# Delta recurrence that stores straight into the big tile, and mixing weights spread over partitions in bf16 parts

## The diff under test

The recurrence writes its sum with VectorE directly into `O`, now ordered by sequence, then time; the store by DMA and `osum` go. The gate stage reads `O` in place; `otile` and its copies go. The weights are split into three bf16 parts, turned to rows by one bf16 matmul with an identity, copied to `turned` (96 rows of 128 tokens) by ScalarE, and spread by bf16 matmuls whose stationary operand, loaded once from memory (`spreads`, 96 x 32 x 128, 768 KB), picks the three rows of one weight column and sums them.

```diff
-                    pool.dma_start(O[:, bass.ds(n * CS * B, CS * B)],
-                                   osum[:, e, :, :].rearrange("p b c -> p (b c)")).then_inc(s_out[e], 16)
...
-                        nc.vector.tensor_tensor(osum[:, e, seqs[g], :], qpart[:, seqs[g], :], p_k[g][:, :, CS:2 * CS],
+                        at = O[:, :].rearrange("p (b t) -> p b t", t=S)[:, seqs[g], bass.ds(n * CS, CS)]
+                        nc.vector.tensor_tensor(at, qpart[:, seqs[g], :], p_k[g][:, :, CS:2 * CS],
                                                 ALU.add).then_inc(s_osum[g], 1)
...
+    PARTS, NS_ = 3, S // 128 * BRANCHES
-        ident, staps = sb("ident_g", [D, D]), sb("staps", [D, SHORT])
+        ident, staps = sb("ident_g", [D, D], BF16), sb("staps", [D, SHORT])
+        spreads = sb("spreads", [PARTS * NS_, NS_, D], BF16)
+        split, turned = sb("split", [128, PARTS, NS_], BF16), sb("turned", [PARTS * NS_, 128], BF16)
...
-                src = O[:, :].rearrange("p (n c) -> p n c", c=B * CS)[:, :, bass.ds(b * CS, CS)]
-                sp.dma_start(otile[:, e, :].rearrange("p (n c) -> p n c", c=CS), src).then_inc(s_o[e], 16)
...
             def spread(b, h):
-                pe.wait_ge(s_soft, SOFT * (b + 1))
+                pe.wait_ge(s_turned, b + 1)
                 if started(b) or h:
                     pe.wait_ge(s_part, W * b + BRANCHES * h)
...
-                        mm = nc.tensor.matmul(p_w[:, g, s * 128:(s + 1) * 128],
-                                              lg[:, 3, c:c + 1].broadcast_to([128, 128]), ident[:, :],
+                        mm = nc.tensor.matmul(p_w[:, g, s * 128:(s + 1) * 128], spreads[:, c, :], turned[:, :],
                                               start=True, stop=True)
...
+            def turn(b):
+                pe.wait_ge(s_soft, SOFT * (b + 1))
+                nc.tensor.matmul(p_h[0:PARTS * NS_, 0, 128:256], split[:, :, :].rearrange("p k c -> p (k c)"), ident[:, :],
+                                 start=True, stop=True).then_inc(s_turn, 1)
...
             def hidden(b, e, i, h):
                 if h == 0:
-                    pe.wait_ge(s_o[e], 16 * (i + 1))
                     if started(b):
-                        pe.wait_ge(s_soft, SOFT * (b - 1) + 1)
+                        pe.wait_ge(s_turned, b)
...
                     project(b - 1, 0)
+                turn(b)
+                if late:
                     project(b - 1, 1)
...
+                act.wait_ge(s_turn, b + 1)
+                if late:
+                    act.wait_ge(s_pw, W * b)
+                nc.scalar.copy(turned[:, :], p_h[0:PARTS * NS_, 0, 128:256]).then_inc(s_turned, 1)
...
+                chain(b, nc.vector.tensor_tensor(view(3), view(2), over(small[:, 3, :]), ALU.mult))
                 if started(b):
-                    dve.wait_ge(s_pw, W * b)
-                chain(b, nc.vector.tensor_tensor(view(3), view(2), over(small[:, 3, :]), ALU.mult))
+                    dve.wait_ge(s_turn, b)
+                chain(b, nc.vector.tensor_copy(split[:, 0, :], lg[:, 3, :]))
+                chain(b, nc.vector.tensor_tensor(lg[:, 2, :], lg[:, 3, :], split[:, 0, :], ALU.subtract))
+                chain(b, nc.vector.tensor_copy(split[:, 1, :], lg[:, 2, :]))
+                chain(b, nc.vector.tensor_tensor(split[:, 2, :], lg[:, 2, :], split[:, 1, :], ALU.subtract))
```

More of the change, by code:

```diff
@@ L1145, in delta_scan @@
         strans, resid, qpart = sb("strans", [D, B, DH]), sb("resid", [D, B, CS]), sb("qpart", [D, B, CS])
-        osum = sb("osum", [D, 2, B, CS])
         p_s = [ps(f"p_s{g}", [D, HALF_B, 2 * CS]) for g in range(2)]
@@ L1149, in delta_scan @@
         p_k = [ps(f"p_k{g}", [D, HALF_B, 2 * CS]) for g in range(2)]
-        s_turn, s_zero, s_in, s_out = sem("d_turn"), sem("d_zero"), [sem("d_in0"), sem("d_in1")], [sem("d_out0"), sem("d_out1")]
+        s_turn, s_zero, s_in = sem("d_turn"), sem("d_zero"), [sem("d_in0"), sem("d_in1")]
         s_ms, s_resid, s_rflip, s_mu, s_uflip, s_mk, s_state, s_sflip, s_qpart, s_osum = (
@@ L1182, in _ @@
             nc.gpsimd.memset(strans[:, :, :], 0.0).then_inc(s_zero, 1)
[L1184 to L1188, removed]
-                    pool.dma_start(O[:, bass.ds(n * CS * B, CS * B)],
-                                   osum[:, e, :, :].rearrange("p b c -> p (b c)")).then_inc(s_out[e], 16)
-            pairs(pool, body)
-            for e in range(2):
-                pool.wait_ge(s_out[e], 16 * STEPS)
         @block.tensor
@@ L1285, in body @@
                         dve.wait_ge(s_qpart[g], n + 1)
-                        if not is_first(i):
-                            dve.wait_ge(s_out[e], 16 * i)
-                        nc.vector.tensor_tensor(osum[:, e, seqs[g], :], qpart[:, seqs[g], :], p_k[g][:, :, CS:2 * CS],
+                        at = O[:, :].rearrange("p (b t) -> p b t", t=S)[:, seqs[g], bass.ds(n * CS, CS)]
+                        nc.vector.tensor_tensor(at, qpart[:, seqs[g], :], p_k[g][:, :, CS:2 * CS],
                                                 ALU.add).then_inc(s_osum[g], 1)
@@ L1304, in gate_mix @@
         headmean, wo, onorm = sb("headmean", [D, D]), sb("wo", [D, D]), sb("onorm", [D, 1])
-        ident, staps = sb("ident_g", [D, D]), sb("staps", [D, SHORT])
+        ident, staps = sb("ident_g", [D, D], BF16), sb("staps", [D, SHORT])
+        spreads = sb("spreads", [PARTS * NS_, NS_, D], BF16)
+        split, turned = sb("split", [128, PARTS, NS_], BF16), sb("turned", [PARTS * NS_, 128], BF16)
         eps = sb("eps_g", [D, 1])
-        otile, short = sb("otile", [D, 2, S]), sb("short", [D, 2, S])
+        short = sb("short", [D, 2, S])
         hid = sb("hid_g", [128, S])
@@ L1317, in gate_mix @@
         p_w = ps("p_w", [D, BRANCHES, T])
-        s_w, s_set, s_o = sem("g_weights"), sem("g_set"), [sem("g_o0"), sem("g_o1")]
-        s_short, s_h, s_hid, s_lg, s_soft, s_exp, s_pw, s_part, s_mix, s_sq, s_mean, s_log, s_rst, s_norm, s_proj, s_out = (
-            sem("g_" + n) for n in ("short", "h", "hid", "lg", "soft", "exp", "pw", "part", "mix", "sq", "mean",
+        s_w, s_set = sem("g_weights"), sem("g_set")
+        s_turn, s_turned, s_short, s_h, s_hid, s_lg, s_soft, s_exp, s_pw, s_part, s_mix, s_sq, s_mean, s_log, s_rst, s_norm, s_proj, s_out = (
+            sem("g_" + n) for n in ("turn", "turned", "short", "h", "hid", "lg", "soft", "exp", "pw", "part", "mix", "sq", "mean",
                                     "log", "rst", "norm", "proj", "out"))
         block = ctx.enter_context(nc.Block())
-        SOFT = 12
+        SOFT = 16
         W = 2 * BRANCHES
@@ L1334, in _ @@
                      (headmean[:, :], w["headmean"][:, :]), (wo[:, :], w["o_proj"][:, :]), (onorm[:, :], w["o_norm"][:, :]),
-                     (ident[:, :], w["ident"][:, :]), (staps[:, :], w["fir_short"][:, :]))
+                     (ident[:, :].bitcast(U16), w["ident_b"][:, :]), (spreads[:, :, :].bitcast(U16), w["spreads"][:, :, :]), (staps[:, :], w["fir_short"][:, :]))
             for dst, src in loads:
                 sp.dma_start(dst, src).then_inc(s_w, 16)
-            def step(b, e, i):
-                if from_third(b):
-                    sp.wait_ge(s_part, W * (b - 1))
-                src = O[:, :].rearrange("p (n c) -> p n c", c=B * CS)[:, :, bass.ds(b * CS, CS)]
-                sp.dma_start(otile[:, e, :].rearrange("p (n c) -> p n c", c=CS), src).then_inc(s_o[e], 16)
-            pipeline(sp, step)
         @block.tensor
         def _(pe):
-            pe.wait_ge(s_w, 160)
+            pe.wait_ge(s_w, 176)
             pe.wait_ge(s_set, 4)
             def spread(b, h):
-                pe.wait_ge(s_soft, SOFT * (b + 1))
+                pe.wait_ge(s_turned, b + 1)
                 if started(b) or h:
@@ L1360, in spread @@
                         c = (h * (T // 128) + s) * BRANCHES + g
-                        mm = nc.tensor.matmul(p_w[:, g, s * 128:(s + 1) * 128],
-                                              lg[:, 3, c:c + 1].broadcast_to([128, 128]), ident[:, :],
+                        mm = nc.tensor.matmul(p_w[:, g, s * 128:(s + 1) * 128], spreads[:, c, :], turned[:, :],
                                               start=True, stop=True)
                     mm.then_inc(s_pw, 1)
+            def turn(b):
+                pe.wait_ge(s_soft, SOFT * (b + 1))
+                nc.tensor.matmul(p_h[0:PARTS * NS_, 0, 128:256], split[:, :, :].rearrange("p k c -> p (k c)"), ident[:, :],
+                                 start=True, stop=True).then_inc(s_turn, 1)
             def hidden(b, e, i, h):
                 if h == 0:
-                    pe.wait_ge(s_o[e], 16 * (i + 1))
                     if started(b):
-                        pe.wait_ge(s_soft, SOFT * (b - 1) + 1)
+                        pe.wait_ge(s_turned, b)
                 elif started(b):
                     pe.wait_ge(s_hid, 2 * b)
-                srcs = (seq_cols(X, b, h * T, T), short[:, e, half[h]], L[:, bass.ds(b * S + h * T, T)], otile[:, e, half[h]])
```

(10 more changed lines are left out.)

## The program it belongs to

```python
def step(S, xs):                       # one chunk of CS = 32 steps, per sequence and head
    q_i, k_i, u_i, w_i = xs
    attn = jnp.where(strict_up, 0.0, q_i @ jnp.swapaxes(k_i, -1, -2))
    u_i = u_i - w_i @ S
    o_i = q_i @ S + attn @ u_i         # "delta" below
    S = S + jnp.swapaxes(k_i, -1, -2) @ u_i
    return (S, o_i)
...
gate_in = jnp.concatenate([hs, short.mean(2), long_.mean(2), delta.mean(2)], -1)
logits = gelu(gate_in @ fg_w1.T + fg_b1) @ fg_w2.T + fg_b2
wgt = softmax(logits / temp, -1)       # 4 weights a token, the first two with a floor, summed to 1 again
o = wgt[..., 0:1] * short + wgt[..., 1:2] * long_ + wgt[..., 2:3] * delta + wgt[..., 3:4] * v
o = o * rsqrt(mean(o * o, -1) + 1e-05) * o_norm_w
return o.reshape(b, l, H * DV) @ o_proj_w.T
```

## The kernel as it stood

| | before |
|---|---|
| median of three runs | 2395.14 us |
| profiled execution, its own time | 2389.49 us |
| profiled execution, span | 2387.5 us |
| TensorE matmul busy | 1884.1 us (79%) |
| VectorE busy | 1368.4 us (57%) |
| ScalarE busy | 889.5 us (37%) |
| GpSimd busy | 1070.8 us (45%) |

### Profiler output for the unedited kernel

One profiled execution on the slowest core, in us unless ns is written; L12 is line 12 of the kernel. 1 busy time (PEld: TensorE's weight loads), 2 busy tenths in 40 slices (PEclk: granted clock), 3 DMA queues, 4 the chain that ended last, 5 costly groups with the idle time before them and its releaser, 6 DMA issues. The chain is left out here.

```text
span 2387.5 us, 52220 instructions
## 1 busy us (share of the span) xinstructions
PE 1884.1 (79%) x20528; PEld 1059.4 (44%) x20528; DVE 1368.4 (57%) x2078; ACT 889.5 (37%) x1318; POOL 1070.8 (45%) x748
## 2 busy tenths in 40 slices
PE   3799999999999999677777663775998773979920
PEld 1244444444444444233444342663665261678820
DVE  4777766665666553168877762674545428334435
ACT  3355555555555554265444420111232520212211
POOL 6999999999999993000000000110332102700055
PEclk9699999999999999889988885898888856999965
DMA  7555555556666551023444443464120030179933
GB/s 248 155 153 154 149 156 155 146 150 151 151 151 149 153 147 31 16 63 81 94 104 116 102 109 74 166 213 121 18 27 9 1 126 18 52 220 290 289 102 93
DMA packets 307964, 292.62 MB, mean 123 GB/s; under 512 B 148127, under 2 KB 215904, under 8 KB 307680
## 3 DMA queue, kind: packets, MB, share of 16 engines
q1 hardware_dynamic: 285138, 264.79, 41.9%
q10 hardware_dynamic: 17038, 13.08, 1.7%
q0 software_dynamic: 5632, 12.59, 1.6%
HBM read 226.44 MB, written 55.57 MB: 118 GB/s over the span
## 5 line engine op out<-in xcount | busy, mean ns | idle before, releaser
L453 POOL TENSOR_TENSOR inject<-brow,dtx 128x512 f32<-128x512 f32 x256 | 472.8, 1847 | 8.4 <-DMA brow<-row_scratch 8.3
L473 POOL TENSOR_TENSOR read<-state,brow 128x512 f32<-128x512 f32 x256 | 381.5, 1490 | 40.8 <-DVE state L502 40.8
L502 DVE TENSOR_TENSOR_SCAN state<-decay,inject 128x512 f32<-128x512 f32 x128 | 250.8, 1969 | 112.6 <-POOL inject L453 75.0
L502 DVE TENSOR_TENSOR_SCAN state<-decay,carry,inject 128x512 f32<-128x512 f32 x128 | 253.8, 1999 | 103.0 <-POOL inject L453 97.5
L175 PE MATMUL p_y<-read,centre 128*128 128x512 f32 x512 | 255.2, 624 | 37.3 <-POOL read L473 37.3
L213 PE MATMUL p_hid<-act,h 128*128 128x512 f32 x512 | 229.7, 592 | 0.0
L223 PE MATMUL p_hid<-gate,h 128*128 128x512 f32 x512 | 229.7, 592 | 0.0
L1181 POOL MEMSET sflip<- 128x256 f32 x1 | 0.3, 312 | 491.2 <-POOLq L682 491.2
L175 PEld LDWEIGHTS p_y<-read,centre 128*128 128x128 f32 x512 | 99.6, 198 | 175.8 <-issue 112.7
L334 ACT ACTIVATE decay<-dt,negA 128x512 f32<-128x512 f32 x256 | 162.9, 708 | 9.1 <-DVE dt L487 8.9
L2052 POOL DMA_INDIRECT G<-result_scratch,POS x64 | 66.6, 1041 | 209.2 <-PEq L2035 190.0
(11 more groups left out here) (259 smaller groups left out, 3326.5 us busy)
## 6 DMA issues: line engine op xcount, KB each, us to landing
brow<-row_scratch SPq DMA_DIRECT2D x256, 512.0 KB, 4.9
wts<-in_experts SPq DMA_DIRECT2D x96, 384.0 KB, 4.2
scan_in<-record_scratch SPq DMA_DIRECT2D x32, 768.0 KB, 4.4
record_scratch<-rec SPq DMA_DIRECT2D x8, 2560.0 KB, 12.5
slot_scratch<-zeros SPq DMA_DIRECT2D x12, 512.0 KB, 4.9
xin<-slot_scratch SPq DMA_DIRECT2D x96, 64.0 KB, 4.0
result_scratch<-ys ACTq DMA_DIRECT2D x96, 64.0 KB, 3.8
upper_scratch<-upper SPq DMA_DIRECT2D x32, 128.0 KB, 3.3
```

What stands on the lines that cost most here:

```text
L453: nc.gpsimd.tensor_tensor(inject[:, k % INJECTS, :], brow[:, k % ROWS, 0, :], dtx[:, k // N % 2, :], ALU.mult).then_inc(s_inj, 1)
L473: nc.gpsimd.tensor_tensor(read[:, k % READS, :], state[:, k % STATES, :], brow[:, k % ROWS, 1, :], ALU.mult).then_inc(s_read, 1)
L502: nc.vector.tensor_tensor_scan(state[:, k % STATES, :], decay[:, n, :], inject[:, k % INJECTS, :], first, ALU.mult, ALU.add).then_inc(s_st ...
```

## Timing with the edit

New time over old: 0.9875, so faster.

The kernel with the change takes 2367.41 us (median of four runs, 2361.8 to 2369.41) against 2395.2 us for the kernel before. The ratio is 0.9875, with a 95% interval from 0.9856 to 0.9895: 27.8 us, or 1.25%, faster. The forecast was 2374 us, within 2358 to 2390.

What follows compares the result with a forecast made beforehand. The prediction took TensorE to be nearly always occupied in the gate stage's cycle, with VectorE waiting on the second spread. It summed 17 us from cycles and 4 us from the store, 21 off 2395, to 2374 us, range 2358 to 2390.

Steps and rivals of the forecast that it cites:

- 2.1 us off each cycle of a sequence: Gate stage: cheaper bf16 weight spreads shorten each cycle of some 24 us by 2.1 us, 17 us over 8 sequences.
- the second spread cannot start before VectorE's first four products end: Gate-stage cycle: the second spread, though its matmuls come earlier, must wait for the first four products, ending at 1752.9.
- The cycle that the prediction read: Gate stage: one cycle of some 24 us, with float32 spreads of 5.72 us (lower clock) and 3.73 us (higher).
- The price of a bf16 spread: Gate-stage spreads: 16 single passes per half at the float32 rows' pace, 2.9 us at lower and 1.9 us at higher clock.
- The longer softmax chain: Gate stage: four more operations, 0.19 us each, plus a mostly hidden turn through TensorE and ScalarE; products about 1.0 us later.
- The drain of the last store: Between recurrence and gate stage, store issued at 1641.44, next block begins at 1646.55: without the store, 4 us off.
- The trade at the start of the gate stage: Gate stage's start: 512 KB copies into otile, 5.3 us each, go; a 768 KB table is loaded; about cancels.
- the recurrence itself never waited for its stores, and stays: Recurrence, before the gate stage: dropping its stores leaves its length unchanged, no gain counted.
- The rival: Gate stage: lower TensorE clock and longer chain grow each cycle by 2 us, to about 2407 us; slower by over 0.2%: 0.07.

## Review

### Why the prediction was right, and where its sum was off

**The main cause of the measured outcome: the bf16 spreads shorten the gate stage by 16.6 of the 27.8 us.** The prediction took 2.1 us off each cycle of a sequence, 17 us over 8 sequences. Measured, the mean of the seven cycles went from 24.1 to 22.1 us, and the stage, from first load to last addition, lost 16.6 us. With the bf16 spreads alone the kernel took 2374.3 us against 2390.3, 16.0 us less, at a mean cycle of 22.1 us; with the direct store alone the cycle stayed at 24.3 us.

**That 17 meets 16.6 is in part luck.** The cycles are not alike. The steady ones, the second to the seventh, went from 24.3 to 22.7 us in the mean, 1.6 us each; the first, in which no previous sequence is finished beside it, went from 22.9 to 18.3 us, 4.6 us. Together that is 14.2 us, and the last sequence after its logits gave 2.1 us more. Two errors of the prediction, told below, worked against each other: the new spreads were cheaper than it took, and it named no next limit.

**Only a part of the spread time lay on the path.** All spreads of the stage took 69.5 us of TensorE before and 24.4 us after, 45.1 us less work for 16.6 us. The prediction held that the second spread cannot start before VectorE's first four products end, and that is what it met: in the fourth cycle of the kernel after TensorE waited 1.27 us for the last of them. In that cycle, counted from the start of the first spread, the second ended after 12.7 us before and 8.3 us after.

**The cycle that the prediction read was not typical.** It took a first spread of 5.72 us as one at the lower clock. That row was granted 0.50 of the full clock for 4.06 us and 0.97 for the rest, and belongs to the longest cycle, 25.7 us. The first spreads of the steady cycles ranged from 3.7 to 5.7 us with the clock, and in five of these six cycles the length was that of the first spread plus 19.94 to 19.96 us: before the change a longer first spread was paid in full, and TensorE held the cycle. After it this is gone: with every spread matmul issued twice, a first spread of 3.57 us lay in a cycle of 21.9 us and one of 2.70 us in a cycle of 23.0 us.

**The price of a bf16 spread was too high.** The prediction priced 16 matmuls at the pace of recorded float32 passes, 2.9 us at the lower and 1.9 us at the higher clock. The rows show 1.91 and 1.07 us, at a granted clock of 0.50 and 1.00. At the higher clock a recorded float32 pass took 3.73 / 32 = 0.117 us, a bf16 matmul 1.07 / 16 = 0.067 us, and a float32 matmul is two such records, 0.233 us. So one bf16 matmul costs 0.29 of a float32 matmul of the same 128 columns and not half. By the Trainium skill, "FP8 and Floating Point Precision", TensorE Precision Notes, true float32 makes four passes through the array; by that rule the factor would be a quarter, and this trace is near it.

**The error bought little, as the cycle's limit had moved.** The prediction did not ask what would bound the cycle next. ScalarE takes the square of the previous sequence ahead of both GELUs; once TensorE was early, that square, which waits for GpSimd's sums, and the table load behind it held both GELUs and not only the first. ScalarE's waits of GELUs for hidden matmuls fell from 20.2 to 1.8 us over the stage. With every spread matmul issued twice the spreads took 17.1 us more over the stage; the first cycle became 1.9 us longer, and the steady ones did not (22.6 us in the mean, 22.7 without). With the square moved between the GELUs the steady cycle was 21.7 us, 1.0 us less, and a GELU waited for the hidden matmuls again. What the timed runs say of that last step is weaker: 0.9857 of the kernel before, against 0.9875 with the change alone, with intervals that overlap. And no run of the kernel after has spreads as long as the float32 ones, so that the bf16 spreads as a whole are shown to give the 16 us, and the shorter TensorE time within them is read from the timelines.

**The longer softmax chain.** Against the gain stood four new operations that split the weights into bf16 parts. The prediction counted four small operations, 0.19 us each, and products about 1.0 us later. In a cycle of the kernel after, the chain's old last operation ends at 1726.80 and its new last one at 1727.68, 0.9 us. The turn was hidden, as said.

**The drain of the last store.** The prediction took 4 us off between the last sum and the next block; it was 5.5 us (5.8 to 0.3). Putting the stores back beside the change brought the 5.8 us back, and leaving out only the last two of them made it 0.3 us again, with a median 5.8 us lower. By the Trainium skill, "DMA: Bandwidth & Descriptors", section "Anatomy of one DMA — SWDGE (gpsimd) path", a DMA issued by GpSimd has a fixed part of about 2 us, most of it completion; no run here separates that part. The traces have 3.3 us from issue to landing for such a 128 KB store, and 0.7 us from the last sum to the issue; the rest of the 5.8 us, the end of the block, is not resolved.

**The trade at the start of the gate stage.** The prediction said that the table's load cancels the copies into `otile`. From the block's first load to the first logits it was 22.7 us before, 19.7 us with the direct store alone, 25.1 us with the bf16 spreads alone, and 22.4 us with both. Two terms of 2 to 3 us do cancel, up to the spread of single profiles: four kernels that also have the table but no `otile` took 22.8 to 23.9 us.

**The step that failed** is "the recurrence itself never waited for its stores, and stays". No instruction was seen to wait for a store there, but the recurrence was 2.0 us shorter, and in the profiles of eight kernels (before, after and six variants) it took 148.6 to 151.8 us with the stores and 145.4 to 146.8 us without. Its loads ran beside the stores, and the median time of a load to landing was 4.3 to 4.4 us in the four with stores and 4.2 us in the four without. One of the last 20 chunks took 4.28 to 4.44 us with stores and 4.20 to 4.24 us without. The waits put down to the loads hardly differ, though: 12.7 to 14.7 us in all with the stores, 12.1 to 13.6 us without. That the recurrence is longer with the stores is shown in profiles; by what contention it is so stays open.

**The rival.** The strongest way to slower was a lower clock for TensorE. It came in part: the granted clock of the gate stage, whose levels are 1.2 and 2.4 GHz, fell from a mean of 0.87 to 0.77 of full speed, and in one cycle the hidden matmuls started at the lower level, right after the first spread. The hidden groups did not run at the lower level from end to end, as the rival had them, and no cycle came out longer than before. What the lower clock cost is not separated; with doubled spread matmuls the mean clock was 0.82 and the steady cycle 22.6 against 22.7 us. The rival's own terms, twice 3.4 us more, 5 us less and 1.0 us for the longer chain, add up to 2.8 us a cycle and not to its 2 us.

**The sum.** 21 us were forecast and 27.8 us measured. In the profiles the gate stage gave 16.6, the drain 5.5 and the recurrence 2.0 us. The other 3.5 us lie before and after, in stages whose code is the same. Their length differs between kernels: the recurrence started anywhere from 1487.2 to 1492.3 us. So they are not assigned to the change.

### What to carry to other kernels

When a change takes work off the engine that seems to hold a cycle, follow the next chain in order, engine by engine, and ask which in-order queue now puts an early operation behind a late one: here 45 us less of TensorE gave 16.6 us, and moving one square on ScalarE was worth another 1.0 us of a steady cycle. A store that no instruction waits for can still have two prices: its drain where the block ends (5.5 us here), and a longer loop beside it (3.7 us over 32 chunks in the means of profiles, by a way that stays open). Look at the cycles one by one before taking a mean: here the first lost 4.6 us and the steady ones 1.6. And when one transfer is traded for another at the start of a stage, look whether the new one could be issued in an earlier stage: the table's load gave back nearly 3 us (this was not tried).

### What the runs showed of the hardware

- Each of 16 matmuls of 128 columns took 0.067 us in bf16 (96 rows of stationary data) and 0.233 us in float32 (128 rows, two records) at the higher clock, load of new stationary data included each time.
- The same 32 recorded float32 passes took 5.72 us at a mean granted clock of 0.64 and 3.73 us at 1.00.
- Doubling TensorE's spread matmuls raised the mean granted clock of the stage from 0.77 to 0.82, and the doubled first spread of one cycle took 2.70 us where a single one took 1.91.
- VectorE's sum took 0.25 us whether it wrote a contiguous tile or runs of 32 elements 4 KB apart in `O`.
